# Pre-activation convolution block on one core: additions and block sums alternate by half image, and an image's three layers move into one TensorE step

## Chip, cores and metric

The kernel runs on one core of a Trainium2 chip. The metric is the device time of one execution in microseconds (us).

## The reference

`x` is 64 images of 256 channels, 64 x 64 pixels, float32. Cut to what matters:

```python
v = gn(x)                                   # group norm, 32 groups of 8 channels, no scale
fs = v.reshape(B, 256, 8, 8, 8, 8).mean(axis=(3, 5))      # 8x8 block means: 64 positions
nb = nine shifted copies of fs (3x3 neighbours, zero padding)
pairs = concat([centre repeated 9 times, nb], axis=-1)    # (B, 64, 9, 512)
h = relu(pairs @ w1 + b1)                   # 256 hidden
h = relu(h @ w2 + b2)                       # 256
agg = (h @ w3 + b3).mean(over the 9 neighbours)           # (B, 64, 256)
out = x + resize(agg, (64, 64), "bilinear")
```

## The kernel before

An image is 4 MB: two tiles `img[:, slot, t, :]` of 128 channels x 4096 pixels (t is called a half here), in a ring of RING = 5 image slots. A half is loaded once, summed, added to in place and stored from the same place. Each engine has its own program, written out by hand: a `step(c)` for image number c, unrolled five times in a loop and written singly for the first and last images (`steps`). Within an engine the order is fixed; between engines there are only semaphores.

The pieces, by engine:

- SP (the DMA queue): `store(c, t)` waits for the four additions of a half (`added`) and issues its store; `reload(c, t)` waits until the store of the slot's former image has landed and issues the load.
- VectorE: `pool_blocks(c, t)` sums the 8x8 blocks of a half (L237); `channel_sums(c)` sums these (L245); `add(c, t)` makes four additions of 1024 pixels, image + b3 + `up_ps` (L253). `up_ps` is PSUM with two chunk buffers.
- TensorE: `shift` (L286, one column of the image for a numerically safe variance), `group_moments` (L295, L298, two columns), `first_layer(c, which)` (L312), `second_layer(c, q)` (L329, q = 0 to 3, two PSUM buffers), `last_layer(c, half)` (L338), and `upsample(c, n)` (L353), n = 0 to 7, one chunk of 1024 pixels each. Chunk n waits until the addition of chunk n - 2 is done.
- ScalarE: `squares(c, t, part)` (L425, 2048 pixels each, four per image), and the reading of PSUM: `read_shift`, `read_moments`, `read_first_layer`, `relu1`, `relu2`, `read_agg`, `middle_part`.
- GpSimd: `statistics` (L540 to L555), `pair_sums` (L570), `fold(c, m)` (L582, L592), `rest_part` and `stack_parts` (L601, L608), which split the result in three bfloat16 parts for `upsample`.

An image passes through three steps. In step c of the kernel before, VectorE makes all eight additions of image c - 2 and then both block sums of image c + 1:

```python
add(shifted(c, -2), 0)
add(shifted(c, -2), 1)
pool_blocks(shifted(c, 1), 0)
pool_blocks(shifted(c, 1), 1)
channel_sums(shifted(c, 1))
```

TensorE in step c begins with the second half of `second_layer` of image c - 1, then makes `group_moments(c)`, `first_layer(c)` and `last_layer(c - 1)` with chunks 2 to 7 of image c - 2 strewn between them, then the first half of `second_layer(c)`, and chunks 0 and 1 of image c - 1. GpSimd runs `statistics(c)` ahead of `fold(c - 1, 1)`.

Of the kernel before, what the change touches and what calls it, by code (L numbers as in the profile page):

```python
# [38 lines left out]
def conv_preact_program(nc, x, w1, w2, w3, biases, up_w, group_w, part_w, out):  # L39
# [16 lines left out]
    assert CT == 2 and HT == 2 and B > RING and (B - 4) % RING == 0 and NCH == 4  # L56
# [4 lines left out]
    with ExitStack() as ctx:  # L61
# [79 lines left out]

        def num(c):
            return c[0] * RING + c[1] if c[0] is not None else c[1]
# [12 lines left out]
        def steps(eng, step, head=2, tail=2):  # L156

            for k in range(head):
                step((None, k), k, None)
            with eng.Fori(0, (B - head - tail) // RING) as r:  # L160
                for k in range(RING):
                    step((r, head + k), None, None)
            for k in range(B - tail, B):
                step((None, k), None, B - 1 - k)

        def early(first, d):

            return first is not None and first < d

        def late(last, d):  # L170

            return last is not None and last < d
# [5 lines left out]
        def _(sp):  # L178
# [32 lines left out]
            def step(c, first, last):  # L211

                if not early(first, 2):
                    store(shifted(c, -2), 0)
                if not early(first, 3) and not late(last, 2):
                    reload(shifted(c, 2), 1)
                if not early(first, 2):
                    store(shifted(c, -2), 1)
                if not early(first, 2) and not late(last, 3):
                    reload(shifted(c, 3), 0)  # L220

            steps(sp, step, head=2 + RING, tail=2 + RING)
            for k in (B - 2, B - 1):
                for t in range(CT):
                    store((None, k), t)
# [7 lines left out]
        def _(dve):  # L233
# [25 lines left out]
            pool_blocks((None, 0), 0)  # L259
            pool_blocks((None, 0), 1)  # L260
            channel_sums((None, 0))
            dve.wait_ge(weights_in, 16 * WEIGHT_DMAS)

            def step(c, first, last):
                if not early(first, 2):
# [7 lines left out]
            steps(dve, step)  # L273
            for k in (B - 2, B - 1):
                for t in range(CT):
                    add((None, k), t)
# [3 lines left out]
        def _(pe):  # L280
            def shift(c, t):

                pe.wait_ge(load_done[slot(c)][t], landed(c))
                if c[0] is not None or c[1] > 0 or t > 0:
                    pe.wait_ge(shift_read, num(c) * CT + t)
                nc.tensor.matmul(shift_ps[:, t:t + 1], group_sb[:, 0, :], img[:, slot(c), t, 0:1],  # L286
                                 start=True, stop=True).then_inc(shift_made, 1)

            def group_moments(c):
# [3 lines left out]
                if c[0] is not None or c[1] > 0:  # L293
                    pe.wait_ge(first_read, num(c))
# [7 lines left out]
            def first_layer(c, which):  # L302
                if which == 0:
                    if c[0] is None and c[1] == 0:

                        pe.wait_ge(weights_in, 16 * WEIGHT_DMAS)
# [11 lines left out]
            def second_layer(c, q):  # L318
# [7 lines left out]
                elif c[0] is not None or c[1] > 0:  # L326
# [15 lines left out]
            def upsample(c, n):  # L342
# [5 lines left out]
                if c[0] is not None or c[1] > 0 or n >= 2:  # L348
# [10 lines left out]
            shift((None, 0), 0)  # L359
            shift((None, 0), 1)  # L360

            def step(c, first, last):

                ups = [] if early(first, 2) else list(range(2, CH))

                def chunks(n):
                    for _ in range(min(n, len(ups))):
                        upsample(shifted(c, -2), ups.pop(0))

                prev = shifted(c, -1)  # L370
                if first == 2:

                    chunks(4)
                if not early(first, 1):
                    second_layer(prev, 2)
                    second_layer(prev, 3)
                group_moments(c)
                if not late(last, 1):
                    shift(shifted(c, 1), 0)
                if first != 2:  # L380
                    chunks(2)
                first_layer(c, 0)
                chunks(1)
                first_layer(c, 1)
                chunks(1)
                for half in range(HALVES):
                    if not early(first, 1):
                        last_layer(prev, half)
                    chunks(1)
                if not late(last, 1):  # L390
                    shift(shifted(c, 1), 1)
                second_layer(c, 0)
                second_layer(c, 1)
                if not early(first, 1):
                    upsample(prev, 0)
                    upsample(prev, 1)

            steps(pe, step, head=3, tail=1)
            second_layer((None, B - 1), 2)
            second_layer((None, B - 1), 3)  # L400

            for n in range(2, CH):
                if n >= CH - HALVES:
                    last_layer((None, B - 1), n - (CH - HALVES))
                upsample((None, B - 2), n)
            for n in range(CH):
                upsample((None, B - 1), n)
# [3 lines left out]
        def _(act):  # L411
# [6 lines left out]
            def squares(c, t, part):  # L418
# [4 lines left out]
                if t or part or c[0] is not None or c[1] > 0:  # L423
                    act.wait_ge(squared, num(c) * 4 + t * 2 + part)
                nc.scalar.activation(junk[:], img[:, slot(c), t, part * SQ:(part + 1) * SQ], ACT.Square,  # L425
                                           bias=shift64[:, slot(c), t:t + 1], scale=-64.0,
                                           accum_out=sq_sum[:, slot(c), t, part:part + 1]) \
                    .then_inc(squared, 1)

            def read_moments(c):  # L430
                act.wait_ge(moments_made, num(c) + 1)

                if c[0] is not None or c[1] > 0:
# [5 lines left out]
            def read_first_layer(c):  # L439
                act.wait_ge(ab_made, num(c) + 1)  # L440

                if c[0] is not None or c[1] > 0:
# [6 lines left out]
            def relu1(c, m):  # L449
                if c[0] is None and c[1] == 0 and m == 0:  # L450
# [6 lines left out]
            def relu2(c, q):  # L457
# [3 lines left out]
                if q == 0 and (c[0] is not None or c[1] > 0):  # L461
# [4 lines left out]
            def read_agg(c, half):  # L466
# [3 lines left out]
                if c[0] is not None or c[1] > 0:  # L470
# [6 lines left out]
            def middle_part(c, half):  # L477
# [3 lines left out]
                if c[0] is not None or c[1] > 0:  # L481
# [5 lines left out]
            for t in range(CT):  # L487
                read_shift((None, 0), t)
                for part in range(2):
                    squares((None, 0), t, part)  # L490
            act.wait_ge(consts_set, 2)

            def step(c, first, last):
                nxt, prev = shifted(c, 1), shifted(c, -1)
                more = not late(last, 1)
                if not early(first, 1):
                    relu2(prev, 2)
                    relu2(prev, 3)
                read_moments(c)
                if more:  # L500
                    read_shift(nxt, 0)
                    squares(nxt, 0, 0)
                read_first_layer(c)
                for half in range(HALVES):
# [172 lines left out]
```

## Time and profile before

| | |
|---|---|
| median of 3 runs | 1507.33 us (1506.98 to 1510.47) |
| span of the profiled execution | 1493.3 us |
| busy: TensorE, VectorE, ScalarE, GpSimd | 73%, 81%, 61%, 52% of the span |
| moved between HBM and SBUF | 539.20 MB, mean 361 GB/s |
| DMA queue of the loads and stores | 90.2% of the 16 engines' span |
| granted TensorE clock, mean | 0.805 of full speed |

The span runs from the first to the last instruction of the one profiled execution; the time around it (the median less the span) is 14.0 us. Full speed of TensorE is 2.4 GHz; the granted clock of a short stretch is 1.00 or 0.50 of it. Busy shares are averages over the whole span; what holds an engine up is read from waits and timelines.

### The profile page before, as it was taken

The page shows a single profiled execution, that of the slowest core. Times are in us where ns is not written, and L with a number is a line of the kernel's source. Part 1 is how long each engine was busy: PE and PEld are TensorE (multiplying, and loading weights), DVE is VectorE, ACT ScalarE, POOL GpSimd, SP SyncE. Part 2 cuts the span into 40 slices and gives each one's busy share as a digit, 9 for nine tenths or more (in the row PEclk, how much of TensorE's full clock was granted, in tenths as well). Part 3 has the DMA queues.
Part 4 walks back from the last instruction along what each step waited for, and adds up shares of the span by engine and source line. Part 5 has one row for each costly group of instructions (what it writes and reads, how often), then busy time and mean ns, then how long its engine had stood idle before and what let it go on. Part 6 is the DMA issues. An engine that isn't in the chain of part 4 may idle for free.

```text
span 1493.3 us, 17419 instructions
## 1 busy us (share of the span) xinstructions
PE 1095.7 (73%) x4224; PEld 740.5 (50%) x4224; DVE 1207.7 (81%) x706; ACT 909.6 (61%) x1665; POOL 778.4 (52%) x1540
## 2 busy tenths in 40 slices
PE   2777778777778777677777777776777777777776
PEld 2545545445455455455454454554554554545543
DVE  5587888887887978887888878888888788788886
ACT  4675566565665665665656656656657556566562
POOL 1555555455555555455554555554555545555553
PEclk9887787787787877877877878878778778788787
DMA  9789999898999999998989999999989899999948
GB/s 360 317 338 370 357 384 359 351 394 351 369 365 375 372 377 358 386 352 366 387 345 378 362 373 367 380 357 380 371 352 391 339 381 366 373 368 379 359 196 338
DMA packets 38635, 539.20 MB, mean 361 GB/s; under 512 B 4454, under 2 KB 5734, under 8 KB 5734
## 3 DMA queue, kind: packets, MB, share of 16 engines
q1 hardware_dynamic: 38622, 539.05, 90.2%
q8 instruction: 5, 0.08, 0.0%
q14 instruction: 8, 0.07, 0.0%
HBM read 270.60 MB, written 268.44 MB: 361 GB/s over the span
## 4 chain that ended last, share of the span: by engine, by line
PE 40%; DVE 27%; POOL 13%; issue 11%; ACT 6%; DMA 1%; SPq 1%; POOLq 1%; ACTq 0%; DVEq 0%
DVE block_sum L237 24%; PE small_ps L312 15%; PE up_ps L353 10%; PE l_ps L338 8%; PE l_ps L329 5%; POOL h L570 4%; ACT junk L425 3%; POOL st L553 3%; DVE img L253 2%; POOL rest L601 2%; PE small_ps L298 2%; POOL norm L555 2%; PE small_ps L295 1%; DMA img<-x_dram 1%; POOL st L543 1%
## 5 line engine op out<-in xcount | busy, mean ns | idle before, releaser
L253 DVE SCALAR_TENSOR_TENSOR img<-img,bias_sb,up_ps 128x1024 f32<-128x1024 f32 x512 | 638.7, 1278 | 257.8 <-PE up_ps L353 254.2
L237 DVE TENSOR_REDUCE block_sum<-img 128x64 f32<-128x4096 f32 x128 | 559.6, 4412 | 17.9 <-DMA img<-x_dram 17.9
L425 ACT ACTIVATE junk<-img,shift 128x2048 bf16<-128x2048 f32 x256 | 511.5, 1998 | 15.6 <-ACT shift L415 4.5
L329 PE MATMUL l_ps<-h,w_sb 128*128 128x288 f32 x1024 | 314.1, 455 | 214.8 <-ACT h L463 141.6
L353 PE MATMUL up_ps<-up_sb,stack 120*128 120x512 bf16 x1024 | 388.1, 479 | 41.0 <-DVE img L253 39.6
L329 PEld LDWEIGHTS l_ps<-h,w_sb 128*128 128x128 f32 x1024 | 200.0, 205 | 300.3 <-ACT h L463 172.5
L582 POOL TENSOR_TENSOR h<-h 128x256 f32<-128x256 f32 (+2 forms) x384 | 192.7, 502 | 286.3 <-ACT h L463 266.2
L570 POOL TENSOR_TENSOR h<-neigh,centre 128x192 f32<-128x192 f32 x384 | 206.6, 573 | 175.5 <-ACT neigh L446 175.5
L312 PEld LDWEIGHTS small_ps<-norm,w_sb 128*128 128x128 f32 x1024 | 234.8, 326 | 101.5 <-POOL norm L555 79.1
L312 PE MATMUL small_ps<-norm,w_sb 128*128 128x64 f32 x1024 | 237.8, 414 | 32.0 <-POOL norm L555 31.8
L445 ACT COPY centre<-small_ps 128x128 f32<-128x128 f32 x64 | 17.0, 266 | 283.3 <-PE small_ps L312 283.3
L353 PEld LDWEIGHTS up_ps<-up_sb,stack 120*128 120x128 bf16 x1024 | 116.2, 130 | 141.6 <-DVE img L253 77.9
L338 PE MATMUL l_ps<-w_sb,nb_sum 128*120 128x256 f32 x512 | 176.1, 479 | 0.0
L338 PEld LDWEIGHTS l_ps<-w_sb,nb_sum 128*120 128x120 f32 x512 | 128.8, 252 | 55.9 <-issue 26.5
L473 ACT ACTIVATE agg<-l_ps 120x256 f32<-120x256 f32 x128 | 49.0, 383 | 133.1 <-PE l_ps L338 133.1
L463 ACT ACTIVATE h<-l_ps,bias_sb 128x288 f32<-128x288 f32 x256 | 114.6, 490 | 24.4 <-PE l_ps L329 24.4
L454 ACT ACTIVATE h<-h,bias_sb 128x576 f32<-128x576 f32 x128 | 99.2, 775 | 3.0 <-POOL h L570 2.6
L601 POOL TENSOR_TENSOR rest<-agg,high 120x256 f32<-120x256 f32 x128 | 85.1, 672 | 25.5 <-ACT high L474 25.4
L540 POOL TENSOR_TENSOR st<-moments,shift 128x2 f32<-128x2 f32 x64 | 12.4, 194 | 163.5 <-ACT moments L436 163.5
L592 POOL TENSOR_TENSOR nb_sum<-h 128x240 f32<-128x240 f32 x128 | 88.4, 690 | 10.0
L608 POOL TENSOR_TENSOR stack<-rest,mid 120x256 bf16<-120x256 f32 x128 | 83.3, 671 | 18.5 <-ACT mid L484 17.9
L295 PE MATMUL small_ps<-chan_sum,group_sb 128*128 128x2 f32 x128 | 26.6, 277 | 80.9 <-DVE chan_sum L245 75.5
(25 smaller groups left out, 552.5 us busy)
## 6 DMA issues: line engine op xcount, KB each, us to landing
img<-x_dram SPq DMA_DIRECT2D x128, 2048.0 KB, 12.6
out_dram<-img SPq DMA_DIRECT2D x128, 2048.0 KB, 7.3
up_sb<-up_w_dram SPq DMA_DIRECT2D x1, 960.0 KB, 11.1
w_sb<-w_dram SPq DMA_DIRECT2D x1, 512.0 KB, 13.2
w_sb<-w_dram SPq DMA_DIRECT2D x2, 256.0 KB, 13.4
group_sb<-group_w_dram SPq DMA_DIRECT2D x1, 128.0 KB, 2.2
bias_sb<-biases_dram SPq DMA_DIRECT2D x1, 3.0 KB, 13.0
part_sb<-part_w_dram SPq DMA_DIRECT2D x1, 0.9 KB, 8.6
```

What stands on the lines that cost most here:

```text
L237: nc.vector.tensor_reduce(block_sum[:, slot(c), t, :].rearrange("p (a b) -> p a b", a=GRID), img[:, slot(c), t, :].rearrange("p (a r b s) ...
L253: nc.vector.scalar_tensor_tensor(out=pix, in0=pix, scalar=b3_sb[:, t:t + 1], in1=up_ps[:, q % 2, :], op0=ALU.add, op1=ALU.add).then_inc(ad ...
L312: mm = nc.tensor.matmul(small_ps[:, col:col + POS], w1_sb[:, which * CT + k, m * P:(m + 1) * P], norm[:, k, :], start=(k == 0), stop=(k == ...
L329: mm = nc.tensor.matmul(l2_ps[:, n, 0:QN], w2_sb[:, k, m * P:(m + 1) * P], h1[:, k, n * QN:(n + 1) * QN], start=(k == 0), stop=(k == HT - 1))
L338: mm = nc.tensor.matmul(agg_ps[0:KUP, half, 0:C], nb_sum[:, k, half].rearrange("p a n -> p (a n)"), w3_sb[:, k, :], start=(k == 0), stop=( ...
L353: mm = nc.tensor.matmul(up_ps[:, q % 2, b * 512:(b + 1) * 512], stack[:, slot(c), half * C + t * P:half * C + (t + 1) * P], up_sb[:, pix:p ...
L425: nc.scalar.activation(junk[:], img[:, slot(c), t, part * SQ:(part + 1) * SQ], ACT.Square, bias=shift64[:, slot(c), t:t + 1], scale=-64.0, ...
L454: nc.scalar.activation(h1[:, m, :], h1[:, m, :], ACT.Relu, bias=b1_sb[:, m:m + 1]) \
L463: nc.scalar.activation(h2[:, m, n * QN:(n + 1) * QN], l2_ps[:, n, 0:QN], ACT.Relu, bias=b2_sb[:, m:m + 1]).then_inc(h2_ready, 1)
L570: ins = nc.gpsimd.tensor_tensor(dst, row3, cen3, ALU.add)
L582: nc.gpsimd.tensor_tensor(h2[:, m, 0:width], h2[:, m, 0:width], h2[:, m, width:2 * width], ALU.add).then_inc(fold_steps, 1)
L601: nc.gpsimd.tensor_tensor(rest[:, cols], agg[:, cols], high[:, cols], ALU.subtract) \
```

## The change

The work of each image is the same. What moves:

- VectorE: block sums of half 0 of image c + 1, the additions of half 0 of image c - 1, block sums of half 1 and the channel sums, the additions of half 1. The additions are those of image c - 1, no longer of c - 2.
- TensorE: in step c `first_layer(c)`, four chunks of image c - 1, all four parts of `second_layer(c)` with two chunks between them, `group_moments(c + 1)`, two chunks, `last_layer(c)`.
- ScalarE and GpSimd: their parts in the same order; on GpSimd `statistics(c + 1)` follows `fold(c, 1)`.
- SP: the stores and reloads of a step in the same order, but the stores are those of image c - 1, and the reloads those of c + 3 and c + 4.

`steps` now runs from step -2 to step 64, and `exists` says whether an image is there (`early` and `late` are gone).

```diff
+        def exists(c, d=0):
+            return c[0] is not None or 0 <= c[1] + d < B
+        def later(c):
+            return c[0] is not None or c[1] > 0
-        def steps(eng, step, head=2, tail=2):
+        def steps(eng, step, ahead, full=FULL):
+            rounds = (B - ahead - full) // RING
+            for k in range(FIRST, full):
+                step((None, k))
+            with eng.Fori(0, rounds) as r:
                 for k in range(RING):
-                    step((r, head + k), None, None)
+                    step((r, full + k))
...
 # SP
+            def step(c):
+                if exists(c, -1):
+                    store(shifted(c, -1), 0)
+                if exists(c, -2) and exists(c, RING - 2):
+                    reload(shifted(c, RING - 2), 1)
+                if exists(c, -1):
+                    store(shifted(c, -1), 1)
+                if exists(c, -1) and exists(c, RING - 1):
+                    reload(shifted(c, RING - 1), 0)
...
 # VectorE
-                    add(shifted(c, -2), 0)
-                    add(shifted(c, -2), 1)
-                if not late(last, 1):
                     pool_blocks(shifted(c, 1), 0)
+                if exists(c, -1):
+                    add(shifted(c, -1), 0)
+                if exists(c, 1):
                     pool_blocks(shifted(c, 1), 1)
                     channel_sums(shifted(c, 1))
+                if exists(c, -1):
+                    add(shifted(c, -1), 1)
...
 # TensorE
+            def step(c):
+                nxt, prev = shifted(c, 1), shifted(c, -1)
+                if exists(c):
+                    first_layer(c, 0)
+                    first_layer(c, 1)
+                for n in range(4):
+                    if exists(c, -1):
+                        upsample(prev, n)
+                if exists(c, 1):
+                    shift(nxt, 1)
+                for q in range(4):
+                    if exists(c):
+                        second_layer(c, q)
+                    if exists(c, -1) and q < 2:
+                        upsample(prev, 4 + q)
+                if exists(c, 1):
+                    group_moments(nxt)
+                if exists(c, 2):
+                    shift(shifted(c, 2), 0)
+                if exists(c, -1):
+                    upsample(prev, 6)
+                    upsample(prev, 7)
                 for half in range(HALVES):
+                    if exists(c):
+                        last_layer(c, half)
...
 # ScalarE
+                if exists(c, -1):
+                    middle_part(prev, 0)
                     middle_part(prev, 1)
+                if exists(c):
+                    read_first_layer(c)
+                if exists(c, 1):
                     squares(nxt, 0, 1)
+                if exists(c):
+                    relu1(c, 0)
+                    relu1(c, 1)
+                if exists(c, 1):
                     read_shift(nxt, 1)
                     squares(nxt, 1, 0)
+                if exists(c):
+                    relu2(c, 0)
+                    relu2(c, 1)
+                if exists(c, 1):
                     squares(nxt, 1, 1)
+                if exists(c):
+                    relu2(c, 2)
+                    relu2(c, 3)
+                if exists(c, 1):
+                    read_moments(nxt)
+                if exists(c, 2):
+                    read_shift(far, 0)
+                    squares(far, 0, 0)
+                if exists(c):
+                    read_agg(c, 0)
+                    read_agg(c, 1)
...
 # GpSimd
-                statistics(c)
-                if not early(first, 1):
-                    fold(prev, 1)
-                pair_sums(c)
-                if not early(first, 1):
+                if exists(c, -1):
                     for half in range(HALVES):
                         rest_part(prev, half)
                     for half in range(HALVES):
                         stack_parts(prev, half)
-                fold(c, 0)
+                if exists(c):
+                    pair_sums(c)
+                    fold(c, 0)
+                    fold(c, 1)
+                if exists(c, 1):
+                    statistics(shifted(c, 1))
```

## Rows read from the trace of the kernel before

**Rows 1.** The page: its engine line, and the main DMA queue

```profile
PE 1095.7 (73%) x4224; PEld 740.5 (50%) x4224; DVE 1207.7 (81%) x706; ACT 909.6 (61%) x1665; POOL 778.4 (52%) x1540
...
q1 hardware_dynamic: 38622, 539.05, 90.2%
```

**Rows 2.** Long windows: busy us (instructions) of each engine, PEclk, DMA share, GB/s

```profile
400.00:600.00 200.00, 151.46 (x584) 102.75 (x585) 165.00 (x99) 122.88 (x228) 108.28 (x215) 0.80 0.92 367
```

**Rows 3.** Waits: engine, line, releaser; total us, times, longest

```profile
DVE img L253 <- PE up_ps L353: 254.2, 191, 11.8
```

**Rows 4.** Timeline of VectorE: start us, us, instructions, idle before

```profile
82.61 0.29 DVE L245 TENSOR_REDUCE chan_sum<-block_sum 128x2 f32<-128x128 f32 x1
...
700.19 4.88 DVE L253 SCALAR_TENSOR_TENSOR img<-img,bias_sb,up_ps 128x1024 f32<-128x1024 f32 x4
706.89 1.28 DVE L253 SCALAR_TENSOR_TENSOR img<-img,bias_sb,up_ps 128x1024 f32<-128x1024 f32 x1 [1.82 <-PE up_ps L353]
709.34 3.90 DVE L253 SCALAR_TENSOR_TENSOR img<-img,bias_sb,up_ps 128x1024 f32<-128x1024 f32 x3 [1.17 <-PE up_ps L353]
713.15 8.74 DVE L237 TENSOR_REDUCE block_sum<-img 128x64 f32<-128x4096 f32 x2
721.93 0.29 DVE L245 TENSOR_REDUCE chan_sum<-block_sum 128x2 f32<-128x128 f32 x1
...
1450.84 0.29 DVE L245 TENSOR_REDUCE chan_sum<-block_sum 128x2 f32<-128x128 f32 x1
```

**Rows 5.** Timeline of all engines, one step: start us, us, instructions, idle before

```profile
701.67 0.19 POOL L540 TENSOR_TENSOR st<-moments,shift 128x2 f32<-128x2 f32 x1 [2.35 <-ACT moments L436]
...
703.58 0.40 POOL L555 TENSOR_TENSOR norm<-norm,st 128x128 f32<-128x128 f32 x1
...
706.64 1.81 PE L312 MATMUL small_ps<-norm,w_sb 128*128 128x64 f32 x8
...
709.09 3.23 POOL L570 TENSOR_TENSOR h<-neigh,centre 128x192 f32<-128x192 f32 x6 [2.72 <-ACT neigh L446]
...
712.35 0.77 ACT L454 ACTIVATE h<-h,bias_sb 128x576 f32<-128x576 f32 x1
...
713.25 2.20 PE L329 MATMUL l_ps<-h,w_sb 128*128 128x288 f32 x8 [1.22 <-ACT h L454]
...
716.01 0.14 ACT L415 ACTIVATE shift<-shift_ps 128x1 f32<-128x1 f32 x1
...
718.27 0.87 ACT L463 ACTIVATE h<-l_ps,bias_sb 128x288 f32<-128x288 f32 x2
...
718.80 3.60 PE L329 MATMUL l_ps<-h,w_sb 128*128 128x288 f32 x8 [2.48 <-ACT h L463]
...
719.22 1.66 POOL L582 TENSOR_TENSOR h<-h 128x256 f32<-128x256 f32 x3 [4.31 <-ACT h L463]
...
720.96 0.69 POOL L592 TENSOR_TENSOR nb_sum<-h 128x240 f32<-128x240 f32 x1
```

**Rows 6.** Short windows, columns as in rows 2

```profile
30.00:40.00 10.00, 5.95 (x16) 4.00 (x15) 9.40 (x4) 6.20 (x10) 3.21 (x6) 1.00 1.00 424
703.00:704.00 1.00, 0.75 (x2) 0.00 (x0) 1.00 (x2) 0.96 (x2) 0.92 (x3) 0.50 0.01 0
706.00:726.00 20.00, 14.99 (x58) 9.77 (x56) 17.85 (x11) 14.27 (x26) 10.23 (x21) 0.83 1.02 397
```

**Rows 7.** Timeline near the kernel's start and end

```profile
46.14 2.89 PE L312 MATMUL small_ps<-norm,w_sb 128*128 128x64 f32 x16 [2.34 <-POOL norm L555]
...
1472.18 1.03 PE L338 MATMUL l_ps<-w_sb,nb_sum 128*120 128x256 f32 x4
...
1476.73 9.68 DVE L253 SCALAR_TENSOR_TENSOR img<-img,bias_sb,up_ps 128x1024 f32<-128x1024 f32 x8 [0.28 <-PE up_ps L353]
```

**Rows 8.** The page's DMA issues: count, KB each, us to landing

```profile
img<-x_dram SPq DMA_DIRECT2D x128, 2048.0 KB, 12.6
out_dram<-img SPq DMA_DIRECT2D x128, 2048.0 KB, 7.3
```

More of the change, by code:

```diff
@@ L139, in conv_preact_program @@
         CH = CT * NCH
+        FIRST, LAST = -2, B
+        FULL = 2
         def num(c):
@@ L154, in landed @@
             return 16 * (c[0] + passes) if c[0] is not None else 16 * passes
-        def steps(eng, step, head=2, tail=2):
-            for k in range(head):
-                step((None, k), k, None)
-            with eng.Fori(0, (B - head - tail) // RING) as r:
-                for k in range(RING):
-                    step((r, head + k), None, None)
[L163 to L172, printed above, removed]
+        def exists(c, d=0):
[7 more added lines that the diff above has]
+            with eng.Fori(0, rounds) as r:
+                for k in range(RING):
+                    step((r, full + k))
+            for k in range(full + rounds * RING, LAST + 1):
+                step((None, k))
         block = ctx.enter_context(nc.Block())
@@ L209, in reload @@
                 load(c, t)
[L211 to L225, printed above, removed]
+            def step(c):
[7 more added lines that the diff above has]
+                    reload(shifted(c, RING - 1), 0)
+            steps(sp, step, RING - 1, 2)
             for k in range(B - RING, B):
@@ L303, in first_layer @@
                 if which == 0:
-                    if c[0] is None and c[1] == 0:
+                    if not later(c):
                         pe.wait_ge(weights_in, 16 * WEIGHT_DMAS)
@@ L358, in _ @@
             pe.wait_ge(group_in, 16)
[L359 to L373, printed above, removed]
-                if not early(first, 1):
[L375 to L385, printed above, removed]
-                for half in range(HALVES):
-                    if not early(first, 1):
[L388 to L407, printed above, removed]
+            def step(c):
+                nxt, prev = shifted(c, 1), shifted(c, -1)
[19 more added lines that the diff above has]
+                    upsample(prev, 7)
+                for half in range(HALVES):
+                    if exists(c):
+                        last_layer(c, half)
@@ L410, in _ @@
+            steps(pe, step, 2)
         @block.scalar
@@ L449, in relu1 @@
             def relu1(c, m):
-                if c[0] is None and c[1] == 0 and m == 0:
+                if not later(c) and m == 0:
                     act.wait_ge(weights_in, 16 * WEIGHT_DMAS)
@@ L485, in middle_part, with step @@
                     .then_inc(mid_made, 1)
[L487 to L490, printed above, removed]
             act.wait_ge(consts_set, 2)
[L493 to L504, printed above, removed]
-                    if not early(first, 1):
-                        read_agg(prev, half)
-                    relu1(c, half)
-                if not early(first, 1):
+            def step(c):
+                nxt, prev, far = shifted(c, 1), shifted(c, -1), shifted(c, 2)
+                if exists(c, -1):
```

69 lines of the change are left out of this document (24 added, 45 removed).

## Prediction

> **What bounds the kernel now.** I read the long stretches first. From 400 to 600 us VectorE is busy 165 of 200 us, TensorE 151, no engine all the time, and the DMA engines 0.92 of it at 367 GB/s [rows 2]; the whole page says the same [rows 1]. So nothing is full, and the wait list has to say who stands for whom: VectorE's additions wait 254.2 us for the upsampled chunks (`up_ps`, L353) [rows 3], 4.0 us for each of 64 images. VectorE's timeline shows where [rows 4]: in a step of about 22 us come four additions without a gap (4.88 us), then one that waited 1.82 us, then three more after 1.17 us, then both block sums in one piece (8.74 us) and the channel sums. The late chunks are those that TensorE makes between the matmuls of `first_layer`; while VectorE is in its 8.74 us of block sums, TensorE gets through its two chunk buffers and stands. The sequence of channel sums gives the step: from 82.61 (image 3) to 1450.84 (image 63) are 60 steps, (1450.84 - 82.61) / 60 = 22.80 us. Before the first of them lie 82.6 us, behind the last 1493.3 - 1450.84 = 42.5 us; sum 82.6 + 1368.2 + 42.5 = 1493.3, the profiled span. The median of the runs is 1507.3, 14.0 more; I add these 14.0 to every span below.
>
> VectorE's own work in a step is 1207.7 / 64 = 18.9 us [rows 1]. So up to 3.9 us a step could go, if nothing else takes its place.
>
> **The change, part by part.** No instruction is added or removed: the same additions, sums, matmuls, stores and loads per image, in another order. I cost three loops, of which the longest is the new step T.
>
> *VectorE.* The new order in a step is block sums of half 0, four additions, block sums of half 1, channel sums, four additions. Work: 4.41 + 4.88 + 4.41 + 0.29 + 4.88 = 18.9 us, with handoffs (the channel sum waits for the block sum: about 0.1; the additions for a chunk: about 0.2) 19.2. Chunks 0 and 1 are made while half 0 is summed, 4 and 5 while half 1 is, so four of eight lie ready in the two buffers; 2, 3, 6 and 7 take 0.6 us each against an addition of 1.2 and stay ahead. The lost 4.0 us are thereby free, where TensorE keeps to that order.
>
> *The layers.* All three layers of image c and then the sums for image c+1 now stand in one step, so a loop runs through four engines once per step. From rows 5: statistics on GpSimd 701.67 to 703.98, 2.31; `first_layer` 16 matmuls, 1.81 for eight, so 3.6 (2.89 in one piece at the start of the kernel [rows 7]); from its end (706.64 + 1.81 = 708.45) by the copies, the pair sums (3.23) and ReLU to 712.35 + 0.77 = 713.12, 4.67. Then ScalarE: shift and a square 716.01 to 718.27, 2.26; two ReLUs of `second_layer`, of which the second waits for its matmuls (0.13 + 1.1 + a chunk of 0.6 + 1.1 = 2.9 after ReLU 1), so that both are done at 3.5; a square, 2.2; two ReLUs, 0.9; then `fold(c, 1)` 0.08 later, 719.22 to 720.96 + 0.69, 2.43. From ReLU 1 to the fold's end 9.2. What is new here: `statistics(c + 1)` stands behind `fold(c, 1)` on GpSimd, where it stood ahead of it; the fold's 2.4 us were hidden and now lie on the loop. Sum: 2.31 + 3.6 + 4.67 + 9.2 + two handoffs of 0.05 = 19.9 us, or 19.1 with the quicker `first_layer`. `last_layer` is hidden under the statistics: it starts at the fold's end and takes 2.1 (1.03 a half [rows 7]) against 2.31.
>
> *The clock.* These are TensorE times mostly at 2.4 GHz. The granted clock is 0.80 in the long stretch [rows 2], and in 703 to 704 us it is 0.50, that is 1.2 GHz [rows 6], after a stretch with the two-column matmuls of the moments, two chunks and a wait for VectorE; eight `second_layer` matmuls took 2.20 us at one level and, after a wait of 2.48, 3.60 at the other [rows 5], a factor of 1.64. The new order has the same kind of thin stretch at the step's end (moments, shift, chunks 6 and 7, the wait for the fold). If the low clock follows there, `last_layer` takes 2.1 x 1.64 = 3.4, no longer under the statistics: 3.4 + 3.6 in place of 2.31 + 3.6, so 19.9 + 1.1 = 21.0. If the clock stays high, 19.1 to 19.9. I take half and half: 20.3.
>
> *DMA.* Each image moves 4.19 MB in and as much out. By the page the queue carried 539.05 MB in 0.902 of 1493.3 us [rows 1], 400 GB/s while busy: 8.39 / 0.400 = 20.96 us a step. Bounds: 397 GB/s between 706 and 726 us, with loads and stores in turn and one short lull (21.1 us a step); 424 between 30 and 40 us, with loads alone (19.8) [rows 6]. I take 20.96, as the page's figure is itself one of loads and stores in turn. Today DMA has slack, shown by stretches without any traffic (0 GB/s in 703 to 704 [rows 6]): the queue waits for the next addition. In the new order the same four transfers of a step are issued at nearly equal distances, about 9.6 us. On SP a load waits for a store that was issued half a step before; a store lands in 7.3 us [rows 8], so this wait is nothing until the queue backs up. When it does, SP stands at the load with the next store and load behind it, but two transfers of 5 us are still queued; the engines don't run dry. An image's store is one step earlier, so the five slots turn over sooner; a load lands in 12.6 us and is wanted some two steps after its issue, which leaves room for a backlog of about a step.
>
> *Sum.* VectorE 19.2, layers 20.3, DMA 20.96. The likeliest T is the largest, 21.0. Start: the order up to the statistics of image 1 is the old one but for one square that now stands ahead of ReLU 1, about 1 us: 45 us (in the profile first_layer of image 1 follows at 46.14 [rows 7]). Then 62 steps to those of image 63, some 19 for its layers, and from there `last_layer` to the end as now, 1493.3 - 1472.18 = 21, with the eight last additions in it [rows 7]. Span 85 + 62 T, time 99 + 62 T: 99 + 1302 = 1401 us.
>
> **Rivals.** (a) *Quicker still.* The clock stays high, and DMA in steady supply comes nearer to its rate for loads. T between 19.2 and 20.6, so 1289 to 1376. For it: gaps of TensorE shrink to about 1 us. Against: 397 GB/s in a stretch that was nearly all busy.
> (b) *TensorE at the low clock in a loop with VectorE.* Chunk 7 waits for the sixth addition of the half-by-half order, and behind it on TensorE stand `last_layer`, `first_layer`, chunk 0. From the first addition of a step: six of them, the block sums and the channel sums between them, 12.3; chunk 7 1.05, last 3.4, first 3.6, chunk 0 1.05, handoffs 0.8: 22.2 us, 1475. It needs the low clock for all four pieces, some 9 us on end; before, falls of that length occur, but not in each step.
> (c) *Slower.* The low clock also takes `second_layer`, which has lost its place between two steps and stands wholly on the loop: sixteen matmuls 7.2 for 4.4 and two chunks 2.1 for 1.2, less 0.3 of slack, is 3.4 on top of 21.0: T 24.3, 1606. It decides from T = (1507.3 - 99) / 62 = 22.7, that is when more than 1.7 us of the 3.4 come in each step. Against it: between chunk 3 and the end of `second_layer` no wait is left, and what came before the 3.60 us was a wait of 2.48.
> (d) *No gain, as the memory is full.* If 367 GB/s of the long stretch were what the memory gives, T stays 8.39 / 0.368 = 22.8 and the time at 1507 to 1513. Against it stands 424 GB/s over 10 us. The Trainium skill (DMA: Bandwidth & Descriptors, Where 436 GB/s comes from) says that transfers between HBM and SBUF are bound at about 358 GB/s per core; by that rule this kernel is at its limit already and the change is worth nothing. The trace disagrees: 424 GB/s [rows 6].
>
> **How the numbers follow.** 0.3% is about 4.5 us, 0.07 us a step; that is what a measurement here can tell. Chances: forecast (T 20.6 to 21.6, 1376 to 1438) 0.47; (a) 0.20; (b) 0.20 (1438 to 1500); (c) 0.09; (d) 0.04. Faster is the forecast, (a) and (b), 0.87; same is (d), 0.04; slower is (c), 0.09. The range takes the forecast whole, the upper half of (a), from 1355 on, and (b) to a little above its price, 1480; left out are (c), (d) and the rest of (a), about 2 in 10.
>
> **What would show it.** Right: the distance of channel sums falls to about 21.0 us; VectorE's wait for `up_ps` falls from 254 us to under 130; the DMA share in 400 to 600 us rises to 0.98 or more at 395 to 405 GB/s, and a wait of TensorE's shift matmul or of the block sums for a load appears. Each part by itself: chunks ready at the first addition after each block sum; `fold(c, 1)` directly ahead of `statistics`; `last_layer` done before the statistics end. Wrong: the DMA share stays near 0.92 and the step is over 21.6 with the clock at or below 0.80, then TensorE's loop holds it (b, or c when `second_layer` takes 3.60); or the share is full at another rate than 400, then the DMA term was mis-sized.

## The result and the profile after

The changed kernel takes 1356.34 us (median of 4 runs, 1353.95 to 1360.98) against 1507.15 for the kernel before (4 runs, 1496.99 to 1510.47): ratio 0.9012, interval 0.8977 to 0.9047. The forecast was 1401, the range 1355 to 1480; the result lies just inside its lower end, and below the forecast's own span (1376 to 1438).

The page of the profile after: the engine line and the main DMA queue, against [rows 1], and the engines' shares of the chain of work that ended last.

```profile
PE 1035.4 (76%) x4224; PEld 683.5 (50%) x4224; DVE 1194.7 (88%) x706; ACT 936.2 (69%) x1665; POOL 780.9 (57%) x1540
...
q1 hardware_dynamic: 38622, 539.05, 97.3%
...
POOL 42%; issue 31%; PE 18%; ACT 3%; POOLq 1%; DMA 1%; SPq 1%; DVE 1%; ACTq 0%
```

The span fell from 1493.3 to 1359.1 us, by 134.2. The profiled execution itself took 1360.98 us, so only 1.9 us lie outside its span. The DMA queue went from 90.2% to 97.3%, and yet GpSimd (42%) and TensorE (18%), not DMA (1%), do most of the work in the chain that ended last; 31% of it is "issue", time in which an engine waited for nothing that the profile shows. The long window [rows 2] and the waits [rows 3], after:

```profile
400.00:600.00 200.00, 156.04 (x638) 102.51 (x639) 182.24 (x110) 143.64 (x255) 118.80 (x236) 0.84 1.00 409
```

```profile
DVE img L253 <- PE up_ps L350: 136.3, 128, 10.4
...
PE shift_ps L283 <- DMA img<-x_dram: 20.5, 4, 9.3
DVE block_sum L237 <- DMA img<-x_dram: 18.1, 5, 8.9
```

VectorE's wait for `up_ps` fell by 254.2 - 136.3 = 117.9 us, against 134.2 for the whole span. The DMA share reads 1.00 at 409 GB/s. But no engine waits for loads in the steady part: four waits of the shift matmul and five of the block sums, 18 to 21 us in each row, 9 us the longest, and in the timeline they stand at the first images. VectorE's timeline of one step, against [rows 4]:

```profile
614.95 0.29 DVE L245 TENSOR_REDUCE chan_sum<-block_sum 128x2 f32<-128x128 f32 x1
615.15 2.46 DVE L253 SCALAR_TENSOR_TENSOR img<-img,bias_sb,up_ps 128x1024 f32<-128x1024 f32 x2
617.95 2.47 DVE L253 SCALAR_TENSOR_TENSOR img<-img,bias_sb,up_ps 128x1024 f32<-128x1024 f32 x2 [0.33 <-PE up_ps L350]
620.34 4.41 DVE L237 TENSOR_REDUCE block_sum<-img 128x64 f32<-128x4096 f32 x1
626.22 4.86 DVE L253 SCALAR_TENSOR_TENSOR img<-img,bias_sb,up_ps 128x1024 f32<-128x1024 f32 x4 [1.46 <-PE up_ps L350]
630.99 4.41 DVE L237 TENSOR_REDUCE block_sum<-img 128x64 f32<-128x4096 f32 x1
635.44 0.29 DVE L245 TENSOR_REDUCE chan_sum<-block_sum 128x2 f32<-128x128 f32 x1
```

The channel sums are 635.44 - 614.95 = 20.49 us apart, and within 0.01 us of 20.48 from image 5 or so to image 62; before, the distance changed from step to step (22.80 in the mean). Behind the channel sums come the additions of the second half: chunks 4 and 5 lie ready, and 0.33 us pass ahead of chunk 6. Behind the next block sum come those of the next image's first half, and VectorE waits 1.46 us for its chunk 0. That wait stands in every step and makes some 90 of the 136.3 us. Something other than VectorE still sets the step, then. The timeline of all engines, from one `fold(c, 1)` to the next:

```profile
618.96 0.70 POOL L564 TENSOR_TENSOR nb_sum<-h 128x240 f32<-128x240 f32 x1
619.61 0.20 POOL L512 TENSOR_TENSOR st<-moments,shift 128x2 f32<-128x2 f32 x1
...
619.71 3.57 PE L335 MATMUL l_ps<-w_sb,nb_sum 128*120 128x256 f32 x8 [1.37 <-POOL nb_sum L564]
...
623.11 1.90 PE L309 MATMUL small_ps<-norm,w_sb 128*128 128x64 f32 x16
...
624.85 0.51 ACT L460 ACTIVATE mid<-rest,part_sb 120x256 bf16<-120x256 f32 x1 [0.39 <-POOL rest L573]
625.27 0.25 ACT L421 COPY centre<-small_ps 128x128 f32<-128x128 f32 x1
...
626.07 3.24 POOL L542 TENSOR_TENSOR h<-neigh,centre 128x192 f32<-128x192 f32 x6
...
629.34 0.78 ACT L430 ACTIVATE h<-h,bias_sb 128x576 f32<-128x576 f32 x1 [0.82 <-POOL h L542]
...
630.24 2.28 PE L326 MATMUL l_ps<-h,w_sb 128*128 128x288 f32 x4 [0.77 <-ACT h L430]
...
637.70 1.67 POOL L554 TENSOR_TENSOR h<-h 128x256 f32<-128x256 f32 x3 [0.32 <-ACT h L439]
...
639.45 0.69 POOL L564 TENSOR_TENSOR nb_sum<-h 128x240 f32<-128x240 f32 x1
```

Read it by what ended each wait. The fold ends (619.66), `last_layer` starts (619.71) and takes 3.57 us for eight matmuls; `first_layer` of the next image follows on TensorE and takes 1.90 for sixteen. ScalarE and GpSimd read and split the aggregate (`agg`, `rest`, `mid`); the copies of `first_layer`'s result stand behind `mid` on ScalarE, and the pair sums behind `stack` on GpSimd. Then pair sums, ReLU 1, `second_layer`, ReLU 2, and the fold, which ends at 640.14: 20.48 us after the last one. The statistics (from 619.61) lie beside `last_layer`.

The clock in short windows of the step before and of the start of this one (columns as in [rows 2]; it is the column ahead of the DMA share):

```profile
608.00:608.50 0.50, 0.24 (x2) 0.12 (x3) 0.50 (x2) 0.02 (x1) 0.50 (x2) 1.00 0.99 426
609.50:610.00 0.50, 0.25 (x1) 0.26 (x2) 0.50 (x1) 0.39 (x3) 0.00 (x0) 0.50 0.92 393
...
619.00:619.50 0.50, 0.00 (x0) 0.00 (x0) 0.50 (x2) 0.50 (x1) 0.50 (x1) 1.00 1.26 524
620.00:620.50 0.50, 0.50 (x2) 0.40 (x2) 0.50 (x2) 0.00 (x0) 0.34 (x3) 0.50 0.76 328
```

It falls to 0.50 (1.2 GHz) twice in each step: after chunks 2 and 3 with their waits, and after the moments, the shift, chunks 6 and 7 and the 1.37 us wait for the fold. The first fall covers the first part of `second_layer` (2.28 us for four matmuls, 630.24 in the step shown), the second covers `last_layer`, which takes 3.57 us in step after step. The Trainium skill (TensorE: Matmul & The Clock Gate, HAM oscillation — how this bites in real kernels) describes a like pattern in a matmul kernel: a wait for DMA that comes in every pass of a loop lowers the clock anew in every pass. The trace agrees as to the pattern, with two falls in every step and a mean clock of 0.835; here the waits are for VectorE and for the fold, and the second experiment shows the wait for the fold without a fall as well.

### The profile page after: what moved, and what is told of

The parts are those of the page before. It is cut to its first block, busy times and chain, and to the rows that moved or that the text cites. A ratio compares the mean times of both kernels' runs of the same rounds, so it can differ in the third digit from the quotient of the medians.

```text
span 1359.1 us, 17496 instructions
## 1 busy us (share of the span) xinstructions
PE 1035.4 (76%) x4224; PEld 683.5 (50%) x4224; DVE 1194.7 (88%) x706; ACT 936.2 (69%) x1665; POOL 780.9 (57%) x1540
## 3 DMA queue, kind: packets, MB, share of 16 engines
q1 hardware_dynamic: 38622, 539.05, 97.3%
## 4 chain that ended last, share of the span: by engine, by line
POOL 42%; issue 31%; PE 18%; ACT 3%; POOLq 1%; DMA 1%; SPq 1%; DVE 1%; ACTq 0%
PE l_ps L335 17%; POOL h L542 15%; POOL h L554 13%; POOL nb_sum L564 6%; POOL stack L580 4%; POOL rest L573 3%; ACT high L450 2%; DMA img<-x_dram 1%; PE l_ps L326 1%; DVE img L253 1%; SPq L198 1%; POOLq L553 1%; ACT junk L401 0%; ACT h L439 0%; POOLq L548 0%
## 5 line engine op out<-in xcount | busy, mean ns | idle before, releaser
L253 DVE SCALAR_TENSOR_TENSOR img<-img,bias_sb,up_ps 128x1024 f32<-128x1024 f32 x512 | 626.7, 1276 | 136.4 <-PE up_ps L350 136.3
L350 PE MATMUL up_ps<-up_sb,stack 120*128 120x512 bf16 x1024 | 316.2, 413 | 135.8 <-DVE img L253 98.3
L326 PE MATMUL l_ps<-h,w_sb 128*128 128x288 f32 x1024 | 354.8, 487 | 51.7 <-ACT h L430 51.7
L326 PEld LDWEIGHTS l_ps<-h,w_sb 128*128 128x128 f32 x1024 | 231.4, 234 | 136.0 <-issue 68.2
L335 PE MATMUL l_ps<-w_sb,nb_sum 128*120 128x256 f32 x512 | 228.6, 628 | 89.1 <-POOL nb_sum L564 89.1
L350 PEld LDWEIGHTS up_ps<-up_sb,stack 120*128 120x128 bf16 x1024 | 90.5, 109 | 285.4 <-DVE img L253 174.7
L309 PEld LDWEIGHTS small_ps<-norm,w_sb 128*128 128x128 f32 x1024 | 129.8, 198 | 8.3
L309 PE MATMUL small_ps<-norm,w_sb 128*128 128x64 f32 x1024 | 123.1, 274 | 0.0
L460 ACT ACTIVATE mid<-rest,part_sb 120x256 bf16<-120x256 f32 x128 | 65.0, 508 | 24.8 <-POOL rest L573 24.8
L450 ACT ACTIVATE high<-l_ps,part_sb 120x256 bf16<-120x256 f32 x128 | 60.0, 469 | 0.0
L283 PEld LDWEIGHTS shift_ps<-img,group_sb 128*128 128x128 f32 x256 | 44.6, 195 | 29.8 <-DMA img<-x_dram 11.6
```

The lines of the kernel that those rows point to most:

```text
L253: nc.vector.scalar_tensor_tensor(out=pix, in0=pix, scalar=b3_sb[:, t:t + 1], in1=up_ps[:, q % 2, :], op0=ALU.add, op1=ALU.add).then_inc(ad ...
L309: mm = nc.tensor.matmul(small_ps[:, col:col + POS], w1_sb[:, which * CT + k, m * P:(m + 1) * P], norm[:, k, :], start=(k == 0), stop=(k == ...
L326: mm = nc.tensor.matmul(l2_ps[:, n, 0:QN], w2_sb[:, k, m * P:(m + 1) * P], h1[:, k, n * QN:(n + 1) * QN], start=(k == 0), stop=(k == HT - 1))
L335: mm = nc.tensor.matmul(agg_ps[0:KUP, half, 0:C], nb_sum[:, k, half].rearrange("p a n -> p (a n)"), w3_sb[:, k, :], start=(k == 0), stop=( ...
L350: mm = nc.tensor.matmul(up_ps[:, q % 2, b * 512:(b + 1) * 512], stack[:, slot(c), half * C + t * P:half * C + (t + 1) * P], up_sb[:, pix:p ...
```

## The experiments

Two theories stood after the result. *DMA*: a share of 1.00 at 409 GB/s is the queue at its limit, 8.39 / 0.409 = 20.5 us an image, which is the step. *Loop*: the chain from fold to fold above is the step, and `last_layer` at the low clock its avoidable piece. The kernel before ran again beside the experiments: at 1507.97 us beside the first, second, third and fifth, at 1498.36 beside the other four. The ratios are to these.

### The transfers alone

All the compute is left out; SP loads each half and stores it back from the same slot, in the same order of issues.

```diff
 def store(c, t):
-    sp.wait_ge(added, num(c) * CH + NCH * (t + 1))
+    sp.wait_ge(load_done[slot(c)][t], landed(c))
...
-@block.vector, @block.tensor, @block.scalar, @block.gpsimd
```

> All computation is left out: SP alone issues the changed kernel's loads and stores, in its order and with its five slots, so the output is a copy of x. This measures the DMA term by itself. Two theories on what sets the changed kernel's step of 20.48 us. Loop theory: a loop through TensorE, ScalarE and GpSimd sets it, part of it at the low clock, and DMA only keeps pace. Then DMA alone is clearly quicker: 8.39 MB at 415 to 425 GB/s is 19.7 to 20.2 us an image, in all 1265 to 1300 us. Memory theory: DMA is full at 409 GB/s and sets the step. Then DMA alone takes the same 20.5 us an image, in all 1315 to 1335 us.

It took 1262.7 us (1262.44 and 1262.97), a little below the time that the loop theory gave. Long windows (one engine column, PEclk, DMA share, GB/s):

```profile
400.00:600.00 200.00, 0.00 (x0) 1.00 1.01 431
```

431 GB/s, in this window and in each of the three that follow it, loads and stores in turn: 8.39 / 0.431 = 19.46 us an image. That is one us less than the step after, so the DMA theory in its plain form falls. Share 1.00 stood beside 409 GB/s, and 1.01 beside 431: a share of 1.00 did not mean that no more could be moved. The Trainium skill's fabric ceiling of 435 GB/s (DMA: Bandwidth & Descriptors, Where 436 GB/s comes from) agrees with this 431; its limit of about 358 GB/s for transfers with HBM does not hold here, where one core runs.

### A quarter of the traffic less

The changed kernel; each store writes only the first half of its pixels, so that half of the output isn't written.

```diff
-sp.dma_start(out_v[...], img[:, slot(c), t, :])
+sp.dma_start(out_v[...][:, 0:SQ], img[:, slot(c), t, 0:SQ])
```

> The changed kernel, but each store writes only the first half of its pixels (the rest of the output is left out), so 6.29 MB move per image in place of 8.39. Loop theory: the step stays 20.48 us, the time within 1340 to 1361 us (the last store is some 2.5 us shorter). Memory theory: DMA needs only 6.29 / 0.409 = 15.4 us an image, the step falls to that of the next bound, 19.2 to 20.0, and the time to 1275 to 1330 us.

The two runs took 1320.13 and 1358.15 us, one in the range of each theory. In the profiled one (1320.13) the steps up to image 38 are of 18.5 to 20.2 us, 19.26 in the mean from image 5 on; then they are 20.8, 20.6, 20.5 and, to the end, 20.48 us. Windows of both parts, and two `last_layer` on either side of the turn:

```profile
200.00:400.00 200.00, 158.94 (x681) 100.42 (x680) 191.92 (x116) 151.72 (x269) 126.60 (x250) 0.88 0.86 327
...
1000.00:1200.00 200.00, 157.82 (x646) 104.84 (x646) 183.18 (x108) 141.82 (x253) 117.46 (x233) 0.83 0.80 305
```

```profile
727.20 1.99 PE L335 MATMUL l_ps<-w_sb,nb_sum 128*120 128x256 f32 x8 [1.36 <-POOL nb_sum L564]
...
765.48 3.67 PE L335 MATMUL l_ps<-w_sb,nb_sum 128*120 128x256 f32 x8 [1.36 <-POOL nb_sum L564]
```

The DMA share is 0.80 in the second part and the step is still 20.48, the same as with all the traffic. So DMA doesn't set this step. But the first part of the same program ran at 19.3: the loop has two ways to run, and which one it takes is not decided by the code alone. The trace shows what differs. `last_layer` takes 1.99 us in nearly every step before the turn (the granted clock is 1.00 from 727.5 to 729 us) and 3.5 to 3.7 in every step after it (0.50 from 766 to 769), behind the same wait of 1.36 us for the fold. What starts the falls stays open. The next kernels act on the loop itself.

### VectorE's order alone

The kernel before, with only VectorE's order changed; the layers stay in two steps.

```diff
+                if not late(last, 1):
+                    pool_blocks(shifted(c, 1), 0)
                 if not early(first, 2):
                     add(shifted(c, -2), 0)
-                    add(shifted(c, -2), 1)
                 if not late(last, 1):
-                    pool_blocks(shifted(c, 1), 0)
                     pool_blocks(shifted(c, 1), 1)
                     channel_sums(shifted(c, 1))
+                if not early(first, 2):
+                    add(shifted(c, -2), 1)
```

> The kernel before with one part of the change: only VectorE's order (block sums of half 0, additions of half 0, block sums of half 1, channel sums, additions of half 1); TensorE, ScalarE, GpSimd and SP stay as before. If the alternation carries the gain, the step falls to 21 us or less and the time to 1400 us or less. If it takes the layers in one step as well, since TensorE still makes chunks 2 to 7 between the matmuls of the first layer and the moments, the step stays near 22.8 and the time at 1480 to 1530 us. I hold the second likelier, 2 to 1.

1429.96 us, ratio 0.9472 (0.9454 to 0.949): 78 of the 151 us, neither of the two times expected; the step is 21.6 us in the mean. The wait for `up_ps`, and VectorE's timeline:

```profile
DVE img L253 <- PE up_ps L355: 206.8, 93, 5.0
```

```profile
624.49 2.46 DVE L253 SCALAR_TENSOR_TENSOR img<-img,bias_sb,up_ps 128x1024 f32<-128x1024 f32 x2
629.34 2.47 DVE L253 SCALAR_TENSOR_TENSOR img<-img,bias_sb,up_ps 128x1024 f32<-128x1024 f32 x2 [2.38 <-PE up_ps L355]
631.72 4.41 DVE L237 TENSOR_REDUCE block_sum<-img 128x64 f32<-128x4096 f32 x1
```

With the chunks strewn between the old order's layers, the additions meet late chunks in fewer places than before, but one wait of 2.38 us stays ahead of chunk 2, in the first half of the image.

### The layers' move alone

The changed kernel, with VectorE's block sums in one piece again.

```diff
                 if exists(c, 1):
                     pool_blocks(shifted(c, 1), 0)
-                if exists(c, -1):
-                    add(shifted(c, -1), 0)
-                if exists(c, 1):
                     pool_blocks(shifted(c, 1), 1)
                     channel_sums(shifted(c, 1))
                 if exists(c, -1):
+                    add(shifted(c, -1), 0)
                     add(shifted(c, -1), 1)
```

> The changed kernel with VectorE's old order inside a step: both block sums of image c + 1 and the channel sums in one piece, then all eight additions of image c - 1. The layers in one step, SP, ScalarE and GpSimd stay as changed. If the layers' move alone carried what the order alone does not (the order alone gave 1430 us), the step stays at 20.5 to 21.5 and the time at 1355 to 1420 us. If both parts are needed together, chunks 2 and 3 wait until VectorE is through 9.2 us of sums, the second layer waits behind them on TensorE and chunks 6 and 7 behind that: from the start of the sums 9.2 + 2.5 for two additions + 1 to the second layer, 6 to its end, 2 to chunk 6, 2.5 for the last additions, 23 us a step or more, 1490 to 1560 us. I hold the second likelier, 3 to 1.

1566.69 us, ratio 1.0459 (1.0421 to 1.0498), a little above the 1490 to 1560 expected; the step is 23.89 us. From the timeline of all engines (the block sums shown are those of the next step):

```profile
603.35 1.03 PE L348 MATMUL up_ps<-up_sb,stack 120*128 120x512 bf16 x2 [4.36 <-DVE img L253]
...
605.65 2.27 PE L324 MATMUL l_ps<-h,w_sb 128*128 128x288 f32 x4
...
616.94 8.74 DVE L237 TENSOR_REDUCE block_sum<-img 128x64 f32<-128x4096 f32 x2
```

While VectorE sums for 8.74 us, chunk 2 waits 4.36 us for the first addition, and all of `second_layer` stands behind it on TensorE. So the move alone costs 68 us, the order alone gives 78, and both give 151: the move pays only with the order, and the order gives twice as much with the move.

### Matmuls that nobody reads, in TensorE's waits

The changed kernel, with 13 bfloat16 matmuls of 384 columns a step into a PSUM buffer that is free just then. They stand where TensorE waits: 3 after chunk 1, 2 after chunk 2, 3 ahead of `second_layer`, 5 ahead of `last_layer`. The two added waits guard the buffer and are met when TensorE comes to them.

```diff
+def filler(c, n):                        # for images that have one before them
+    for _ in range(n):
+        nc.tensor.matmul(l2_ps[:, 1, 0:384], up_sb[:, 0:P], up_sb[:, 0:384],
+                         start=True, stop=True)
...
 upsample(prev, 1)
+pe.wait_ge(agg_read, num(c) * HALVES)
+filler(c, 3)
 upsample(prev, 2)
+filler(c, 2)
...
 shift(nxt, 1)
+filler(c, 3)
...
 upsample(prev, 7)
+pe.wait_ge(h2_ready, num(c) * 4 + 4)
+filler(c, 5)
```

> The changed kernel with 13 more matmuls a step whose result nobody reads (384 columns, bfloat16, into a PSUM bank of the second layer that is free then): three after chunk 1, two after chunk 2, three ahead of the second layer, five ahead of the last layer, all where TensorE waits. The output stays the reference's. Loop theory: the granted clock rises from 0.835 to above 0.95, the last layer falls from 3.4 us to 2.1 and the first part of the second layer from 2.28 to 1.16, the loop to some 18.0 us; then VectorE's 19.2 us or the full DMA queue is the bound, step 19.2 to 20.3, time 1275 to 1345 us. Memory theory: the clock may rise, but the step stays at 20.5 and the time within 1345 to 1361 us. If the clock does not rise, the run says nothing on either.

1308.28 us, ratio 0.869 (0.8659 to 0.872): 48 us faster than the changed kernel, with more work on TensorE. The mean clock is 0.934, a little short of the 0.95 expected. Windows, two groups of matmuls, and a wait:

```profile
200.00:400.00 200.00, 167.51 (x829) 108.98 (x827) 192.23 (x114) 151.58 (x272) 127.81 (x250) 0.95 1.01 429
...
1000.00:1200.00 200.00, 164.22 (x789) 107.50 (x788) 185.29 (x110) 145.52 (x259) 119.96 (x235) 0.92 1.01 418
```

```profile
603.04 2.33 PE L335 MATMUL l_ps<-w_sb,nb_sum 128*120 128x256 f32 x8
...
612.33 1.23 PE L326 MATMUL l_ps<-h,w_sb 128*128 128x288 f32 x4 [0.26 <-ACT h L442]
```

```profile
PE shift_ps L283 <- DMA img<-x_dram: 50.0, 28, 9.1
```

In the step shown `last_layer` takes 2.33 us for 3.57 (from step to step 1.89 to 3.3), the first part of `second_layer` 1.23 for 2.28. The step is 19.25 us in the mean, VectorE's own floor, up to image 32 or so, and 19.99 after that, where TensorE's shift waits for loads: 28 times in all, 4 of them at the start. The loop theory holds: the low clock was what the step could lose. And behind it lies the next limit.

### The same with a quarter of the traffic less

The edit of the second experiment on top of the last one; half of the output isn't written.

> The kernel with the 13 unread matmuls a step and, in addition, stores of only the first half of the pixels (the rest of the output is left out). It tells what held the filler kernel at 1308 us. If its second half, with steps of 18.5 to 22.6 us and TensorE's shift waiting for loads, is the DMA queue at its limit of 431 GB/s (19.5 us an image), a quarter less traffic makes the step 18.5 to 19.4 throughout, the waits for loads vanish after the start, and the time is 1230 to 1285 us. If the clock falling again in some steps is the cause, the time stays within 1295 to 1315 us.

1278.15 us, ratio 0.8534 (0.8494 to 0.8574).

```profile
200.00:400.00 200.00, 167.56 (x828) 109.07 (x827) 192.23 (x114) 151.58 (x272) 127.63 (x250) 0.95 0.86 329
...
1000.00:1200.00 200.00, 167.51 (x820) 108.86 (x819) 193.28 (x116) 152.34 (x273) 127.73 (x254) 0.94 0.87 330
```

```profile
PE shift_ps L283 <- DMA img<-x_dram: 20.1, 4, 9.2
```

The step is 19.25 us to the end, VectorE busy 192 to 193 of 200 us, and the shift's waits for loads are 4 again. So the second part of the kernel with fillers is held up by its transfers. That fits a loop which at 19.25 us a step is quicker than the 19.46 of the transfers alone, eats up the slack of the five slots, and then waits. Why a step then takes 19.99 and not 19.46 was not tried.

### Only the five ahead of the last layer

```diff
+pe.wait_ge(h2_ready, num(c) * 4 + 4)
+filler(c, 5)          # after upsample(prev, 7); none elsewhere
```

> The changed kernel with only the five unread matmuls ahead of the last layer; the output stays the reference's. It tells which of the two low-clock stretches of a step costs the time: the one that begins ahead of the last layer (last layer 3.4 us in place of 2.1) or the one ahead of the second layer (first part 2.28 in place of 1.16). If each costs about its own excess, this kernel gets half of the filler kernel's gain: step 19.2 to 19.9, 1300 to 1335 us. If the low clock only moves to another place, the step stays near 20.4 and the time within 1340 to 1361 us.

1312.43 us, ratio 0.8778 (0.8738 to 0.8818), near the 1308.28 of all thirteen (timed beside other runs of the kernel before; by the ratios it is some 13 us behind), at a mean clock of 0.875.

```profile
200.00:400.00 200.00, 165.14 (x747) 105.75 (x745) 192.43 (x114) 153.32 (x274) 128.96 (x256) 0.90 1.01 431
...
1000.00:1200.00 200.00, 158.25 (x694) 103.05 (x692) 178.73 (x107) 142.66 (x255) 120.44 (x238) 0.86 1.00 410
```

```profile
617.95 2.28 PE L326 MATMUL l_ps<-h,w_sb 128*128 128x288 f32 x4 [0.24 <-ACT h L442]
...
628.87 1.99 PE L335 MATMUL l_ps<-w_sb,nb_sum 128*120 128x256 f32 x8 [0.55 <-POOL nb_sum L576]
```

From image 5 to image 33 the step is 19.38 us in the mean, against 19.26 with all thirteen; from image 32 on it is 20.04, with waits for loads. Up to image 33 `last_layer` takes 1.9 to 2.0 us in all but two steps, and the first part of `second_layer` still 2.28 in about two steps of three. So it is the fall of the clock at `last_layer` that costs; the one at `second_layer`, where it stays, is then nearly free: 0.12 us a step.

### Statistics ahead of the fold

The changed kernel; on GpSimd the order of two calls is exchanged.

```diff
-fold(c, 1)
 if exists(c, 1):
     statistics(shifted(c, 1))
+if exists(c):
+    fold(c, 1)
```

> The changed kernel with one edit on GpSimd: the statistics of image c + 1 ahead of the second fold of image c, as in the kernel before. The prediction put the fold's 2.4 us on the loop because the statistics stand behind it. If that reading is right, this edit takes 2.3 to 2.4 us off the step as far as VectorE's 19.2 allows: 1275 to 1320 us. If the loop runs from the fold to the last layer and on by ScalarE to the pair sums, with the statistics hidden under the last layer, the edit puts the statistics' 2.3 us and the wait for the moments on the loop: step 22.5 to 23.5, 1480 to 1545 us. I hold the second likelier, 4 to 1.

1552.48 us, ratio 1.0365 (1.0327 to 1.0402), above the 1480 to 1545 that the loop theory gave. One step:

```profile
609.84 0.19 POOL L512 TENSOR_TENSOR st<-moments,shift 128x2 f32<-128x2 f32 x1 [1.06 <-ACT moments L412]
...
611.75 0.40 POOL L527 TENSOR_TENSOR norm<-norm,st 128x128 f32<-128x128 f32 x1
...
612.11 1.67 POOL L554 TENSOR_TENSOR h<-h 128x256 f32<-128x256 f32 x3
...
614.59 3.41 PE L335 MATMUL l_ps<-w_sb,nb_sum 128*120 128x256 f32 x8 [2.68 <-POOL nb_sum L564]
```

`last_layer` starts after statistics and fold, and had waited 2.68 us for the fold. If the loop ran from the fold through the statistics, as the prediction's sum for the high clock had it, this order would have shortened it; it made the step 3.1 us longer (23.6).

## Why the prediction was right and wrong

**What bounded the kernel, and the direction: right.** VectorE waited for chunks at places that its 8.74 us of block sums made; with the halves in turn the wait fell by 117.9 us. It did not go to nothing, and 136.3 is just over the 130 that the prediction named. One reading behind it failed: chunks 4 and 5 lie ready behind their block sum, but chunk 0 does not; it is made only behind `last_layer`, `first_layer` and `stack` and came 1.46 us late in each step.

**VectorE's term, 19.2: right.** With the clock kept up and less traffic the step is 19.25.

**The DMA term, 20.96, which was the forecast: mis-sized.** It took the rate while busy (400 GB/s) for the rate at the limit; the transfers alone measured 431, 19.46 us an image. Even the 424 GB/s of a stretch of loads [rows 6], the upper bound, was below it. The sign that the prediction itself had named, waits for loads in the steady part, was absent. The share and rate that it named came close (1.00 at 409 for 0.98 at 395 to 405), and taken alone they would have seemed to bear it out: they follow from 8.39 MB per 20.48 us, whatever sets the step.

**The layers' term, 20.3: near the size, in part by luck.** Measured 20.48, between the 19.1 to 19.9 with the clock high and the 21.0 with it low. `last_layer` ran at the low clock, which the prediction had given half a chance: 3.57 for its 3.4. It stands on the loop and the statistics lie beside it, not the other way round as in the sum for the high clock; the experiment on GpSimd's order shows it. The sign that `last_layer` is done before the statistics end was absent too (623.28 against 621.92). And the price of `first_layer` was misread. The prediction took its 3.6 for a time mostly at 2.4 GHz; its eight matmuls at 706.64 us [rows 5] ran at 1.2, as this window of the kernel before shows:

```profile
704.00:709.00 5.00, 4.97 (x20) 4.32 (x21) 2.35 (x2) 0.44 (x2) 2.13 (x4) 0.50 0.62 262
```

In the changed kernel all sixteen took 1.90 at the high clock. By pieces: from the fold's end to that of `first_layer` 619.66 to 625.01, 5.35 for 5.9 (`first_layer` made good what `last_layer` lost); from there to ReLU 1's end at 630.12, 5.11 for 4.67 (the copies behind `mid`, the pair sums behind `stack`); and to the fold's end 10.02 for 9.2 (in it 2.28 for the first part of `second_layer`). With `first_layer` at 1.90 the sum for the high clock would have been 18.2; that the term came near 20.48 comes of this price, set too high, against others set too low: the statistics in place of a slow `last_layer`, the 4.67 and the 9.2.

**Rival (a), in whose span the time fell,** said that the clock stays high and DMA gives more. DMA could give more; the clock did not stay high (0.835). The kernel with fillers comes near to this rival: 1308.28, within its 1289 to 1376, at a clock of 0.934. **Rival (b)** needed the low clock for four pieces on end; `last_layer` ran at it, `first_layer` behind it did not. **Rival (c)** came in half: `second_layer`'s first part ran at 1.2 GHz, 2.28 for 1.23, but with `last_layer` quick the loop has slack for it, and it was nearly free. (By its own terms the 24.3 of that rival is 24.4.) **Rival (d)** is refuted by 409 and 431 GB/s.

**The 14.0 us "around": wrong.** They were not time outside the span (1.9 us) but the distance of one quick execution of the kernel before from the median. The start and end were 1359.1 - 62 x 20.48 = 89.3 us for the 85 forecast. The account: 1401, less 62 x 0.52 = 32 for the step, less 12.1 for what lies around, plus 4.3 for the ends, is 1361, the profiled 1360.98. Of the 40 us, the DMA term is 32 and the "around" 12, less the 4 of the ends. The measured median lies only 1.3 us inside the range, in the span of rival (a).

**Left open:** why the program with fewer stores ran at 19.3 us a step and then locked into 20.48. Its trace shows what differs, `last_layer` at 1.99 us and then at 3.5 to 3.7, and that the 1.36 us wait ahead of it stands in both parts, so that the length of this wait alone does not decide. Nothing was run that would show what does.

## What to carry to other kernels

Where a producer has two buffers, split the consumer's other work so that the buffers fill during each piece; and change the producer's order with it, since here one alone gave half the gain and the other a loss. A busy share near 1 does not say that the DMA queue is full: time the transfers alone before taking them for the limit. Where a small matmul on the loop follows a wait of TensorE, and runs at the low clock, matmuls that nobody reads, put into the wait, can pay: five a step gave 44 us here by the two medians, some 35 by the ratios to the kernel before.

## What the runs showed of the hardware

The DMA share stood at 1.00 for 409 GB/s and at 1.01 for 431. The step of the changed kernel repeated within 0.01 us for nearly 60 images, and one program (with fewer stores) ran at 19.3 us a step and then at 20.48 without any change in its instructions. Eight matmuls of 128 x 256 in float32 took 3.57 us mostly at 1.2 GHz and 1.99 at 2.4 GHz, behind the same wait; sixteen of 128 x 64 took 1.90 at 2.4 GHz and 1.81 for eight at 1.2. Thirteen added matmuls a step raised the mean clock from 0.835 to 0.934 and took 48 us off the kernel.
